# One 128-column identity product for both swapping heads of a side in a delta-rule scan

**Profiler page.** One profiled execution on the slowest core, in us unless ns is written; L12 is line 12 of the kernel. 1 busy time (PEld: TensorE's weight loads), 2 busy tenths in 40 slices (PEclk: granted clock), 3 DMA queues, 4 the chain that ended last, 5 costly groups with the idle time before them and its releaser, 6 DMA issues. The chain is left out here.

```text
span 4892.3 us, 142944 instructions
## 1 busy us (share of the span) xinstructions
PE 3636.1 (74%) x59892; PEld 2736.3 (56%) x59892; DVE 2364.3 (48%) x5781; ACT 1725.9 (35%) x3144; POOL 1208.3 (25%) x1192
## 2 busy tenths in 40 slices
PE   6512469965888888888888856888399988879626
PEld 5401445543767666667767744666367755446425
DVE  5560343444656565666656545455511125756522
ACT  1101123423545454545445523333133432324212
POOL 0115200003535354544435430000000001111044
PEclk6556756967999999999999988999699997979659
DMA  1212320000010111101010112221000000000035
GB/s 54 77 54 59 93 96 1 1 1 20 24 29 24 38 33 34 43 23 40 22 38 24 37 57 69 86 79 72 27 10 0 0 5 1 1 5 2 18 77 148
DMA packets 134262, 186.20 MB, mean 38 GB/s; under 512 B 19129, under 2 KB 91908, under 8 KB 133572
## 3 DMA queue, kind: packets, MB, share of 16 engines
q1 hardware_dynamic: 109507, 130.34, 9.3%
q0 software_dynamic: 24192, 47.50, 3.1%
HBM read 103.53 MB, written 74.09 MB: 36 GB/s over the span
## 5 line engine op out<-in xcount | busy, mean ns | idle before, releaser
L2973 PE MATMUL d_pB<-d_lev 64*64 64x64 f32 x4096 | 296.4, 221 | 9.5 <-issue 9.4
L2976 PE MATMUL d_pB<-d_lev,ident 64*64 64x64 f32 x4096 | 290.5, 219 | 10.1 <-issue 10.1
L2221 POOL MEMSET a_zeros<- 128x512 f32 x2 | 1.0, 524 | 1187.9 <-POOLq L180 1187.9
L2953 PEld LDWEIGHTS d_pA<-d_lev 64*64 64x64 f32 x4096 | 175.8, 133 | 189.2 <-issue 188.7
L3404 DVE TENSOR_TENSOR d_lev<-d_pA,d_lev 128x384 f32<-128x384 f32 x384 | 207.6, 553 | 134.4 <-PE d_pA L2961 134.4
L634 ACT ACTIVATE f2e_hid<-f2e_pH,f2e_b 128x500 f32<-128x500 f32 x256 | 173.3, 677 | 269.5 <-PE f2e_pH L607 268.4
L2953 PE MATMUL d_pA<-d_lev 64*64 64x64 f32 x4096 | 242.2, 231 | 32.9 <-ACT d_lev L3157 14.7
L3157 ACT ACTIVATE d_lev<-d_pB 128x384 f32<-128x384 f32 x384 | 177.4, 486 | 223.8 <-PE d_pB L2976 222.6
L2961 PE MATMUL d_pA<-d_lev 64*64 64x128 f32 x3072 | 244.1, 272 | 5.7 <-issue 5.6
L597 PEld LDWEIGHTS f2e_pY<-f2e_w,f2e_hid 128*125 128x125 f32 x2048 | 231.7, 188 | 23.1 <-issue 22.1
L607 PE MATMUL f2e_pH<-f_xT,f2e_w 128*128 x512 | 227.0, 586 | 18.8 <-DMA f2e_w<-in_L_ffn_w 18.8
(11 more groups left out here) (661 smaller groups left out, 10377.4 us busy)
## 6 DMA issues: line engine op xcount, KB each, us to landing
k_planes<-zero SPq DMA_DIRECT2D x1, 15872.0 KB, 43.8
a_kT<-in_L_attn_k SPq DMA_DIRECT2D x16, 900.0 KB, 4.6
a_vT<-in_L_attn_v SPq DMA_DIRECT2D x16, 900.0 KB, 6.4
d_plane<-k_planes SPq DMA_DIRECT2D x16, 896.0 KB
k_kept<-d_plane SPq DMA_DIRECT2D x8, 896.0 KB
o_kept<-k_kept SPq DMA_DIRECT2D x16, 448.0 KB
tok_xT<-in_xT SPq DMA_DIRECT2D x16, 375.0 KB
f_rows<-f_outbox SPq DMA_DIRECT2D x12, 448.0 KB
```

Source lines behind the costliest of these rows:

```text
L2953: nc.tensor.matmul(near[half(r), 0, j, :], stay[half(r), T, j, :], stay[half(r), A, j, :], start=True, stop=True)
L2973: nc.tensor.matmul(far[half(1 - r), 2, j, :], swap[half(r), A, j, :], swap[half(r), X_, j, :], start=True, stop=False)
L2976: mm = nc.tensor.matmul(far[half(1 - r), 2, j, :], core.ident[half(r), half(r)], swap[half(r), X_, j, :], start=False, stop=True)
```

**Timings so far.**

| | before |
|---|---|
| median of 3 runs | 4898.1 us (4886.41 to 4930.81) |
| profiled execution, its own time | 4894.06 us |
| span of its trace | 4892.3 us |
| TensorE matmul busy | 3636.1 us (74%), 59892 records |
| TensorE weight load busy | 2736.3 us (56%), 59892 records |
| VectorE busy | 2364.3 us (48%) |
| ScalarE busy | 1725.9 us (35%) |
| identity product of the levels, L2976 | 290.5 us busy, 4096 records |

**Computes.**

```python
def step(S, x):
    qt, kt, vt, bt, gt = x
    S = S * jnp.exp(gt)[..., None, None]
    kv = jnp.einsum('bhk,ebhkv->ebhv', kt, S)
    delta = (vt[None] - kv) * bt[..., None]
    S = S + kt[None, :, :, :, None] * delta[..., None, :]
    ot = jnp.einsum('bhk,ebhkv->ebhv', qt * scale, S)
    return (S, ot)
_, o = jax.lax.scan(step, S0, xs)
```

**Change tried.** In levels 2 to 5, the swapping heads' two identity products of 64 columns in each half `r` become one of 128 columns, placed before the products A·X, which accumulate onto it. In levels 2 to 4 the T products of both heads come ahead of it.

```diff
                         mm.then_inc(S["stay_there"], 1)
-                        for j in range(2):
-                            if lv < NL - 1:
+                        if lv < NL - 1:
+                            for j in range(2):
                                 for r in range(2):
                                     nc.tensor.matmul(far[half(1 - r), 1, j, :], swap[half(r), A, j, :], swap[half(r), T, j, :],
                                                      start=True, stop=True)
+                        for r in range(2):
+                            nc.tensor.matmul(far[half(1 - r), 2, :, :], core.ident[half(r), half(r)], swap[half(r), X_],
+                                             start=True, stop=False)
+                        for j in range(2):
                             for r in range(2):
-                                nc.tensor.matmul(far[half(1 - r), 2, j, :], swap[half(r), A, j, :], swap[half(r), X_, j, :],
-                                                 start=True, stop=False)
-                            for r in range(2):
-                                mm = nc.tensor.matmul(far[half(1 - r), 2, j, :], core.ident[half(r), half(r)], swap[half(r), X_, j, :],
-                                                      start=False, stop=True)
+                                mm = nc.tensor.matmul(far[half(1 - r), 2, j, :], swap[half(r), A, j, :], swap[half(r), X_, j, :],
+                                                      start=False, stop=j == 1)
                         mm.then_inc(S["swap_there"], 1)
```

**Forecast.** The prediction took the delta scan to be bound by TensorE, its busiest engine, with the swapping heads' side ending last in each level. Saving 10 ns in 512 places gave 5 us at best; it forecast 4893 us, range 4872 to 4912 us.

**Effect.** Faster: a run takes 1.0% less time than it did.

| | before | after |
|---|---|---|
| median | 4892.26 us (4872.31 to 4930.81, 4 runs) | 4835.74 us (4828.77 to 4838.41, 4 runs) |
| ratio, 95% interval | | 0.9899, 0.985 to 0.9949 |
| profiled execution, its span | 4894.06 us, 4892.3 us | 4834.45 us, 4832.7 us |
| first to last subtraction `d_wv<-d_v,d_wv` of VectorE, once in each of the 64 tiles | 1191.6 to 2893.8, 1702.2 us | 1167.4 to 2827.3, 1659.9 us |
| TensorE records, matmul | 59892 | 57844 |

The kernel became 56.5 us faster. Of the 59.6 us between the two spans, 42.3 us lie in the scan; 24.2 us lie ahead of it, where nothing was changed, and -6.9 us behind it. The first part is scatter of single executions: in a later trace of the kernel before with 256 instructions added the scan's first subtraction is at 1190.1 us, in two others with fewer added it is at 1155.8 and 1154.2 us.

The account below looks back on a forecast made before the run.

Parts of the forecast that it names:

- array time: Delta scan, swapping heads' identity products: 230 ns become 220 ns per level and group, 5 us in all, on the path at best.
- no wait for the wide product: Heads' own products accumulate right behind the identity product; waiting instead would cost 160 ns in 512 places, 82 us, giving 4980 us.
- fewer records buy nothing beyond this ... issue is not the limit: Scan levels on TensorE: 32 loads follow in 0.46 us, 14 ns each, so fewer records gain nothing beyond the 5 us.

**Why the prediction was wrong.**

Forecast were 4893 us with a range of 4872 to 4912 us; the changed kernel took 4835.74 us, 56.5 us or about 1.0% below before.

**The main cause is the place of the scan's loop in TensorE's instruction stream.** The stream is fetched in packets of 16.4 kB, and TensorE's stops that no semaphore ends lie multiples of 256 instructions apart, the boundaries of blocks. The kernel before happened to have its loop where a block begins 51 instructions behind the loop's first; there each jump back took 4.96 us in the median and two fetches started within it, 0.35 us apart or less. The change took 192 instructions out ahead of the loop, and with that moved it to where the jump takes 3.4 us and a single fetch starts within it. With 13 products whose results nobody reads put ahead of the loop, and nothing of the change, the kernel before took 4854.11 us in place of 4917.94 us (ratio 0.9839); with 32 such products 4834.07 us in place of 4876.57 us (0.9921); with 64, exactly 256 instructions, it was back near its old time, 4895.94 us beside 4908.55 us (0.9971), with the jump of 4.8 us. The jump itself gives 1.5 us six times, 9 us. The rest is in the passes. In the traces of the five kernels at this bad place a pass of 8 tiles took 219 to 225 us, 222.5 us on the mean; in the six at other places it took 214 to 217 us, 215.3 us on the mean. Of these 7.2 us the jump is 1.3 us on the mean. The stops of over 0.23 us at the blocks' boundaries added up to 15 us in a pass (mean of the five) against 12 us (mean of the six), 3 us more. And TensorE's clock was granted at the lower of its two levels, 1.2 GHz, for 15.3 us of a pass on the mean of the five (12.5 to 18.8) against 12.1 us (9.1 to 17.6); at most half of the 3.2 us more is lost by that, 1.6 us. The clock falls, among other places, while the engine stands in the jump: in the kernel before it was 0.67 on the mean in the 10 us from 1674 us, behind one jump.

**What is left for the change itself.** On one chip the changed kernel took 4809.65 us unmoved and 4828.9 us moved by 32 products; the kernel before at a good place took 4834.07 us. On another chip it was 4833.16 against 4854.11 us. So 5 to 24 us remain for fewer instructions and less array time together, and the place alone gave the kernel before 43 to 64 us. Which of the two the remainder belongs to stays open: fillers of 8 columns that put the old instruction count back left 26 us of gain at the bad place, though leaving out seven eighths of the identity products' columns brought only 10 us. The good places compared are not the same place, and single places may differ by some us.

**Right in size: array time, 10 ns saved in each of 512 levels and groups, 5 us.** In the level the wide identity product takes 220 ns as forecast; the 5 us were not measured by themselves. Taking all of them to be on the path was too much: about 100 us of array time taken from the same product at the same instruction count gave 10 us (interval from 21 us less to 1 us more) at the bad place.

**Right: no wait for the wide product.** One way to slower was that the heads' own products wait 160 ns in each of the 512 places until the wide product has left the array, which would give 4980 us. They start 0.22 us after it began, while its records still run (0.39 us), so this did not happen.

**Wrong: "fewer records buy nothing beyond this ... issue is not the limit".** This is the step that failed: it put what 4096 records fewer do to the arrival of instructions at nothing. It took the pace of a burst, 32 loads in 0.46 us, for what TensorE can be given over a long stretch. A burst runs on instructions that are there already. Between the starts of two block fetches of the scan lie 3.4 us or more in about 95 of 100 cases, and 4.2 to 4.6 us in the middle, so over a stretch the engine hardly gets more than 256 instructions in 3.4 us, 13 ns each, while a level runs 96 (48 weight loads and 48 matmuls) in 0.92 us, 9.6 ns each. A level uses instructions faster than they come, and at a block's boundary the engine stands still, in the middle of a product: of 585 such stops of over 0.5 us, 19 of 20 end 2.2 to 3.2 us behind the start of a fetch. The forecast read the levels only. The idle time in TensorE that no semaphore ended was in the trace of the kernel before, the largest entry in the view of waits over 1300 to 2700 us (waiting, and what ended it: us in total, times, the longest):

```profile
PE d_pM L2987 <- issue: 40.0, 12, 5.2
```

These are the first products behind the jump, six times at the jump itself and six times at the stop in the middle of their group. The 1.44 us stops in the middle of a level were there too, and a change to the number of instructions ahead of the loop moves all of them.

The order of the products, a second reason one might give, had no part: with the identity product first but in two halves the kernel took 4911.63 us beside 4917.94 us (0.9991).

What stays open is how far the bad place reaches. Of the places tried (blocks that begin 39, 51, 115, 179, 243 and 255 instructions into the loop) only 51 is bad, and only the longer loop was run there; whether the changed kernel would lose its gain at 51 is not shown. What the bad place does at the jump is seen in the packets, two fetches within the jump where the others have one; why 12 instructions decide it is not. The part of the gain that lies in the passes and not in the jump was seen in sums of stops, not taken apart stop by stop.

**What to carry to other kernels.**

Where a busy engine runs a long body with a loop around it, count its stops that no semaphore ends: if they repeat at the same instruction in each pass and lie a multiple of 256 instructions apart, the engine waits for its instructions, as the starts of the fetches can confirm, and a change that adds or removes some will move the time for reasons that have nothing to do with what it computes. Before crediting such a change with one per cent, run the old kernel with some dead instructions ahead of the loop, at two or three distances, and compare best with best. To put a loop at a given place, count from the loop's first instruction and not from the record of the jump: the latter was off by 12 instructions here and led one run past its place. A pace read from a burst of records is no bound for a stretch longer than a block.

**What the hardware showed that had not been expected.**

- A jump back over 44 to 46 blocks of instructions costs TensorE 3.3 to 3.9 us with one fetch behind its start and 4.8 to 5.2 us with two. A fetch is a packet of 16.4 kB that takes 0.9 to 2.0 us alone (1.4 us or less in about 95 of 100) and up to 2.9 us when there are two.
- Dead work made the kernel faster: 13 products of 64 columns ahead of the loop, 64 us less.
- Inside a pass single stops reach 5.4 us in the changed kernel, and 6.2 us when it was moved by 32 products, with no jump near. The view of waits of the changed kernel has them ahead of one product, five times in 1400 to 2560 us:

```profile
PE d_pC L3013 <- issue: 21.5, 5, 5.4
```

At these stops the fetch itself is late. In the eleven traces there are 38 such stops with over 4 us from one start to the next; at each the fetch had started 8.1 to 11.0 us behind the one before it, and in between the DMA engines moved 169 to 243 GB/s of other data, where the loops have 29 to 30 GB/s on the mean. Around one of them, in the changed kernel, these are the 9 us ahead of the fetch, and the 9 us behind (same columns as the earlier trace rows; the last three numbers are the clock, the DMA share and GB/s):

```profile
1582.00:1591.00 9.00, 6.08 (x200) 5.54 (x197) 3.50 (x9) 2.31 (x6) 2.45 (x3) 1.00 0.95 216
1591.00:1600.00 9.00, 6.61 (x182) 5.73 (x183) 3.69 (x7) 3.03 (x5) 0.11 (x1) 0.81 0.09 20
```

So the long stops coincide with the bulk loads of a pass. That the fetch waits behind them was not tested by a run.
